# Edge counts by one-hot products: two sets of lead slots taken in turn, the loop's chunk in the middle of a block, and no closing product

## Chip, cores and metric

The program runs on one core of one Trainium2 chip. The metric is the device time of one execution in microseconds (us). Before the change the median of three runs is 7460.17 us (7450.98 to 7466.71).

## What is computed

The reference is a chain of eight layers (four graph layers, four feed-forward layers with experts) over a graph of 3125 nodes with 53125 edges. The layer `L2_gnn` applies three graph attention convolutions, and all three walk the same edges:

```python
edge_index = jnp.stack([src, dst])          # (2, 53125)
loop = jnp.arange(N)                        # N = 625, self loops of the first 625 nodes
src = jnp.concatenate([edge_index[0], loop])
dst = jnp.concatenate([edge_index[1], loop])
def gat_conv(x, src, dst, W, a_src, a_dst, b):
    h = x @ W
    alpha = leaky_relu((h @ a_src)[src] + (h @ a_dst)[dst], 0.2)
    ex = jnp.exp(alpha - segment_max(alpha, dst)[dst])
    w = ex / (segment_sum(ex, dst)[dst] + 1e-16)
    return segment_sum(h[src] * w[:, None], dst) + b
```

The kernel turns this into dense work: it first writes a matrix of how often each edge (destination, source) occurs, the self loops included, and the three convolutions read that matrix. The stage that the change touches, `count_edges`, makes this matrix of 3125 x 3125 small whole numbers once.

## The kernel before

The edges are sorted by destination and lie in the memory as 425 chunks of 125 edges. The 3125 destinations are cut into 125 blocks of 25 (`BLOCKS`). For each block a small table in memory (`block_chunks`) says which chunk is its first, how many rounds of its loop it needs beyond four, and how many rounds the blocks before it had. `block_of` (L144) reads two words of it into registers on each engine that asks, checks them, and takes them apart.

A chunk's edges are counted as a product of two 0/1 matrices in bf16. `low` (125 edges x 125) marks the source's place within its tile of 125 nodes. `cell` (125 edges x 625) marks the pair of destination within the block (25) and source tile (25). VectorE (DVE) makes both by comparing a row of numbers with a value per edge, and TensorE (PE) adds `low`-transposed times `cell` into PSUM, in two halves of 325 and 300 columns (`HALVES`), so two matmuls with one weight load each per chunk.

The queues in the stage, each written out by hand with loops at run time:

- **DVE** per block: waits until the products of the fourth lead chunk of the block before are done (`used[LEAD - 1]`, L710), makes the `low` of four lead chunks in one operation (L711), their four `cell` (L705, called from L713), then in a loop (L715) a fifth `low` (L717) and `cell` into a slot of their own, after `used[LEAD]`. There is one set of slots, five in all.
- **PE** per block (`products`, L730): reads the table, waits for a free accumulator (`block_kept`, L734), for the `low` (L735), and for each `cell` (`ready`, L725); ten matmuls (L727), the last two in the loop of L738; then two closing matmuls of 13 and 12 columns (L743) that end the sums. In the blocks of the first five source tiles these two also add the self loops, in the other 100 blocks they multiply by zeros (`none16`). They release `block_done`.
- **ACT** per block: two copies out of PSUM into `turned` (L775), then `block_kept`. The accumulator has two turns, so PE may be two blocks ahead of it.
- After each five blocks (a step, 25 in all; one tile of 125 destinations) PE transposes `turned` in 25 transposes (L751, `turns`), which stand behind the first block of the next step; ACT copies them to `total` (L783), once the store before has landed (`stored`, L780), and SyncE (SP) stores them (L800). SP's queue first holds stores of zeros for the expert layers (L796), which have nothing to do with the counts but go through the same queue ahead of the first store.

How a wait is attached decides what it holds up. A wait on a register instruction holds the engine's sequencer, which reads the program. A wait on a weight load holds that load, while the sequencer goes on.

Of the kernel before, what the change touches and what calls it, by code (L numbers as in the profile page):

```python
# [19 lines left out]
BF16 = mybir.dt.bfloat16  # L20
# [3 lines left out]
ALU = mybir.AluOpType  # L24
# [5 lines left out]
P = 125  # L30
T = N // P
# [6 lines left out]
BLK = 25  # L38
# [7 lines left out]
LEAD = 4  # L46
# [62 lines left out]
def tile(t):  # L109
    return bass.ds(t, 1)  # L110
# [533 lines left out]
HALVES = ((0, 13), (13, 12))  # L644
# [3 lines left out]
def count_edges(nc, g, counts, expert_rows):  # L648

    with Phase(nc) as ph:  # L650
# [4 lines left out]
        lo = ph.sb("lo", [P, CH + PAD])  # L655
        key = ph.sb("key", [P, CH + PAD])
        base_i = ph.sb("base_i", [P, BLOCKS], I32)
        base = ph.sb("base", [P, BLOCKS])
        ident16 = ph.sb("ident16", [P, P], BF16)
        none16 = ph.sb("none16", [P, BLK], BF16)  # L660
        low = ph.sb("low", [P, LEAD + 1, P], BF16)
        cell = ph.sb("cell", [P, LEAD + 1, BLK, T], BF16)
        turned = ph.sb("turned", [P, T, P])
        total = ph.sb("total", [P, N], U16)
        acc = ph.psum("acc", [P, 2, 2, 512])
# [2 lines left out]
        setup = ph.sem("setup")  # L668
        ready = ph.sem("ready")
        low_ready = ph.sem("low_ready")  # L670
        used = [ph.sem(f"used{k}") for k in range(LEAD + 1)]
        block_done = ph.sem("block_done")
        block_kept = ph.sem("block_kept")
        flip_ready = ph.sem("flip_ready")
        flip_kept = ph.sem("flip_kept")
        zeroed = ph.sem("zeroed")
        stored = ph.sem("stored")
        block = ph.block()
        SETUP = 10

        @block.gpsimd
        def _(pool):
            pool.iota(base_i[:], pattern=[[BLK * T, BLOCKS]], base=0, channel_multiplier=0).then_inc(based, 1)

        @block.vector
        def _(dve):
            then = Steps(dve, setup)
            then(dve.tensor_copy(ident16[:], g.ident[0:P, 0:P]))
            then(dve.memset(none16[:], 0.0))
            then(dve.tensor_copy(srcf[:], g.src[:]))  # L690
            then(dve.tensor_scalar(scaled[:], srcf[:], 4195.0, None, ALU.mult))
            then(dve.tensor_copy(hi_i[:], scaled[:]))
            then(dve.tensor_scalar(hi_i[:], hi_i[:], 19, None, ALU.arith_shift_right))
            then(dve.tensor_copy(hi[:], hi_i[:]))
            then(dve.scalar_tensor_tensor(out=lo[:], in0=hi[:], scalar=-float(P), in1=srcf[:], op0=ALU.mult, op1=ALU.add))
            then(dve.scalar_tensor_tensor(out=key[:], in0=g.dstf[:], scalar=float(T), in1=hi[:], op0=ALU.mult, op1=ALU.add))
            dve.wait_ge(based, 1)
            then(dve.tensor_copy(base[:], base_i[:]))
            for k in range(LEAD + 1):
                dve.sem_inc(used[k], 1)  # L700
            dve.sem_inc(block_kept, 2)
            dve.sem_inc(flip_kept, 4)

            def cells(b, k, c):
                dve.tensor_scalar(cell[:, k].rearrange("p d h -> p (d h)"), g.iota[:, 0:BLK * T], base[:, tile(b)], key[:, chunk_at(nc, c)],  # L705
                                  ALU.add, ALU.is_equal).then_inc(ready, 1)

            with dve.Fori(0, BLOCKS) as b:
                first, rounds, before = g.block_of(dve, b)
                dve.wait_ge(used[LEAD - 1], b + 1)  # L710
                dve.tensor_tensor(low[:, 0:LEAD], g.iota[:, 0:P].unsqueeze(1).to_broadcast([P, LEAD, P]),  # L711
                                  lo[:, chunk_at(nc, first, LEAD)].unsqueeze(2).to_broadcast([P, LEAD, P]), ALU.is_equal).then_inc(low_ready, 1)
                for k in range(LEAD):  # L713
                    cells(b, k, first + k)
                with dve.Fori(0, rounds) as i:  # L715
                    dve.wait_ge(used[LEAD], before + i + 1)
                    dve.tensor_scalar(low[:, LEAD], g.iota[:, 0:P], lo[:, chunk_at(nc, first + i + LEAD)], None, ALU.is_equal).then_inc(low_ready, 1)  # L717
                    cells(b, LEAD, first + i + LEAD)

        @block.tensor  # L720
        def _(pe):
            pe.wait_ge(setup, SETUP)

            def add(at, v, k, start=False):
                pe.wait_ge(ready, v + 1)  # L725
                for h, (d, n) in enumerate(HALVES):
                    last = pe.matmul(at[:, h, 0:n * T], low[:, k], cell[:, k, d:d + n].rearrange("p d h -> p (d h)"), start=start, stop=False)  # L727
                last.then_inc(used[k], 1)

            def products(j, s, loops):  # L730
                b = j * TB + s
                _, rounds, before = g.block_of(pe, b)
                at = acc[:, turn_of(nc, b)].rearrange("p a s n -> p (a s) n")
                pe.wait_ge(block_kept, b + 1)  # L734
                pe.wait_ge(low_ready, before + b + 1)  # L735
                for k in range(LEAD):
                    add(at, before + b * LEAD + k, k, start=(k == 0))
                with pe.Fori(0, rounds) as i:  # L738
                    pe.wait_ge(low_ready, before + b + i + 2)
                    add(at, before + b * LEAD + i + LEAD, LEAD)  # L740
                for h, (d, n) in enumerate(HALVES):
                    own = at[:, h, 0:n * T].rearrange("p (d h) -> p d h", h=T)[:, :, tile(j)].rearrange("p d h -> p (d h)")
                    last = pe.matmul(own, ident16[:], ident16[:, s * BLK + d:s * BLK + d + n] if loops else none16[:, 0:n], start=False, stop=True)  # L743
                last.then_inc(block_done, 1)

            def turns(j):
                pe.wait_ge(block_kept, (j + 1) * TB + 2)
                for f, (a, e) in enumerate(FLIPS):
                    pe.wait_ge(flip_kept, j * len(FLIPS) + f + 1)
                    for h in range(a, e):  # L750
                        last = pe.transpose(flip[:, f % 4, (h - a) * P:(h - a + 1) * P], turned[:, h], g.ident[0:P, 0:P])  # L751
                    last.then_inc(flip_ready, 1)

            def step(j, loops):
                products(j + 1, 0, loops)
                turns(j)
                for s in range(1, TB):
                    products(j + 1, s, loops)

            for s in range(TB):  # L760
                products(0, s, True)
            with pe.Fori(0, LOOPED - 1) as j:
                step(j, True)
            with pe.Fori(LOOPED - 1, T - 1) as j:
                step(j, False)
            turns(T - 1)

        @block.scalar
        def _(act):
            def keeps(j):  # L770
                for s in range(TB):
                    b = j * TB + s
                    act.wait_ge(block_done, b + 1)
                    for h, (d, n) in enumerate(HALVES):
                        last = act.activation(turned[:, :, s * BLK + d:s * BLK + d + n].rearrange("p h d -> p d h"),  # L775
                                              acc[:, turn_of(nc, b), h, 0:n * T].rearrange("p a (d h) -> p (a d) h", h=T), ACT.Copy)
                    last.then_inc(block_kept, 1)

            def lays(j):
                act.wait_ge(stored, j * 16 + 16)  # L780
                for f, (a, e) in enumerate(FLIPS):
                    act.wait_ge(flip_ready, j * len(FLIPS) + f + 1)
                    act.activation(total[:, a * P:e * P], flip[:, f % 4, 0:(e - a) * P], ACT.Copy).then_inc(flip_kept, 1)  # L783

            keeps(0)
            with act.Fori(0, T - 1) as j:
                lays(j)
                keeps(j + 1)
            lays(T - 1)
# [1778 lines left out]
```

## Time and profile before

| what | value |
|---|---|
| median of the runs | 7460.17 us |
| the profiled execution | 7463.49 us, of it the span 7461.9 us |
| busy over the whole span | PE 66%, PE weight loads 55%, DVE 37%, ACT 29%, POOL 34% |
| stage `count_edges` | 1002 to 1646 us of the span |
| in it, from 1132 us on | the blocks after the wait for the first store |

An "x" with a number in a row is a count of instructions. A time in brackets in a row of the timeline is how long the engine had been idle, and behind the arrow is what the profile takes as the release.
### The profile page before, as it was taken

The numbers are of one execution on the slowest core, as the hardware profiler recorded it, in microseconds if no ns is written. First come the engines' busy times: TensorE is split into PE (matmuls) and PEld (weight loads), VectorE is DVE, ScalarE is ACT, GpSimd is POOL, SyncE is SP. The second block draws the span as 40 slices with busy tenths as digits, with TensorE's granted clock in tenths as the row PEclk, the third lists the DMA queues.
The fourth block names the chain that finished last, engine by engine and source line by source line (L and its number), as shares of the span: only waits on it lengthen the run. The fifth ranks groups of instructions, "written<-read, shape, count | busy, mean of one in ns | idle before, by whom it ended". The sixth has DMA issues, their size and how long they took to land. (4 is left out here: it accounts for less than half of the span.)

```text
span 7461.9 us, 101616 instructions
## 1 busy us (share of the span) xinstructions
PE 4927.4 (66%) x23535; PEld 4080.2 (55%) x23536; DVE 2771.5 (37%) x5663; ACT 2158.8 (29%) x4741; POOL 2543.0 (34%) x2089
## 2 busy tenths in 40 slices
PE   3666635552626666685998989739946665776646
PEld 2555525542415554374886868638825554455535
DVE  4444435551032223102886959610022222122243
ACT  1000004442511112242665656525411112111132
POOL 2667700003057772111000000030037774477700
PEclk7777768885956667897998989869956666566668
DMA  2333320002223331031111101022113332233300
GB/s 80 82 81 85 82 88 38 34 33 59 78 69 85 85 85 31 17 111 57 50 43 49 57 36 56 20 81 79 45 50 80 85 85 50 62 85 85 80 13 19
DMA packets 360433, 465.18 MB, mean 62 GB/s; under 512 B 191533, under 2 KB 275292, under 8 KB 360348
## 3 DMA queue, kind: packets, MB, share of 16 engines
q0 software_dynamic: 262016, 293.64, 15.5%
q1 hardware_dynamic: 80262, 152.80, 5.9%
q10 hardware_dynamic: 18070, 17.79, 0.8%
q8 instruction: 31, 0.51, 0.0%
q14 instruction: 54, 0.44, 0.0%
HBM read 377.73 MB, written 84.20 MB: 62 GB/s over the span
## 5 line engine op out<-in xcount | busy, mean ns | idle before, releaser
L605 POOL DMA_INDIRECT p_message<-node_table,p_index x1275 | 1554.4, 1219 | 736.8 <-ACT p_index L597 505.7
L639 PE MATMUL p_acc<-p_spread,p_message 125*128 125x160 f32 x5100 | 1349.0, 424 | 652.9 <-DMA p_message<-node_table,p_index 358.8
L639 PEld LDWEIGHTS p_acc<-p_spread,p_message 125*128 125x128 f32 x5100 | 1095.7, 275 | 906.9 <-issue 831.5
L2158 PE MATMUL p_acc<-p_H,p_eT 125*125 125x256 f32 x3750 | 823.6, 378 | 0.0
L1131 POOL IOTA p_order_i<- 125x200 int32 x3 | 1.1, 374 | 2365.0 <-SPq L78 2365.0
L2158 PEld LDWEIGHTS p_acc<-p_H,p_eT 125*125 125x125 f32 x3750 | 695.3, 187 | 106.0
L597 ACT COPY p_index<-src_col 125x1 int32 x1275 | 240.1, 191 | 1682.5 <-PE p_acc L639 1641.5
L888 POOL DMA_INDIRECT p_message<-edge_table,p_index x425 | 582.2, 1370 | 253.0 <-issue 253.0
L625 DVE TENSOR_TENSOR AT<-AT,p_acc 128x320 f32 x75 | 36.6, 488 | 1317.1 <-PE p_acc L639 1317.1
L619 DVE TENSOR_SCALAR p_spread<-node_number,dst_value,edge_weight_col 125x160 f32 x1275 | 396.2, 386 | 196.8 <-issue 196.8
L1079 PE MATMUL p_acc<-p_message,p_spread 125*125 125x260 f32 x1666 | 426.1, 422 | 59.4 <-DVE p_message L1007 59.4
L1439 PE MATMUL p_up<-p_xT,p_w1s 128*128 128x125 f32 x3056 | 392.9, 287 | 97.4 <-ACT p_xT L1474 71.1
L1439 PEld LDWEIGHTS p_up<-p_xT,p_w1s 128*128 128x128 f32 x3056 | 379.0, 201 | 129.8 <-ACT p_xT L1474 67.3
L1079 PEld LDWEIGHTS p_acc<-p_message,p_spread 125*125 125x125 f32 x1666 | 348.2, 211 | 129.2 <-issue 61.4
L727 PE MATMUL p_acc<-p_cell,p_low 125*125 125x325 bf16 x1250 | 239.7, 346 | 256.6 <-DVE p_cell L705 172.9
L1494 DVE TENSOR_TENSOR p_rows_out<-p_down,p_b2s 125x256 f32<-125x256 f32 x136 | 57.8, 425 | 919.9 <-PE p_down L1448 844.7
L1448 PE MATMUL p_down<-p_w2s,p_hid 128*125 128x256 f32 x1528 | 365.7, 389 | 3.4 <-ACT p_hid L1479 2.3
L481 PE MATMUL p_turned<-identity,p_slot 125*128 125x125 f32 x400 | 86.5, 364 | 408.2 <-DVE p_slot L449 403.4
L1479 ACT ACTIVATE p_hid<-p_up,p_b1s 128x125 f32<-128x125 f32 x764 | 273.4, 366 | 241.0 <-PE p_up L1439 197.9
L727 PEld LDWEIGHTS p_acc<-p_cell,p_low 125*125 125x125 bf16 x1250 | 182.6, 156 | 284.1 <-issue 229.9
L2081 ACT ACTIVATE p_eT<-p_turned 125x500 f32<-125x500 f32 (+1 forms) x525 | 251.3, 539 | 203.5 <-PE p_turned L2151 186.8
L1448 PEld LDWEIGHTS p_down<-p_w2s,p_hid 128*125 128x125 f32 x1528 | 283.0, 193 | 45.7 <-ACT p_hid L1479 7.8
(399 smaller groups left out, 6704.9 us busy)
## 6 DMA issues: line engine op xcount, KB each, us to landing
p_count<-edge_counts SPq DMA_DIRECT2D x75, 762.9 KB
p_message<-node_table,p_index POOLq DMA_INDIRECT x1275, 4.1
edge_counts<-p_total SPq DMA_DIRECT2D x25, 762.9 KB
p_rows_in<-dealt ACTq DMA_DIRECT2D x139, 125.0 KB
made<-p_rows_out SPq DMA_DIRECT2D x136, 125.0 KB
p_w1s<-in_L_ffn_W POOLq DMA_DIRECT2D x16, 1024.0 KB
p_dst_all<-dst_row SPq DMA_DIRECT2D x26, 531.2 KB, 5.7
p_w2s<-in_L_ffn_Wd POOLq DMA_DIRECT2D x8, 1024.0 KB
```

Of the source, the lines that this page charges most:

```text
L597: act.copy(index[:, k:k + 1], g.src[:, bass.ds(r * R_CH + k, 1)]).then_inc(index_ready, 1)
L605: pool.indirect_dma_start(message[:, k, :], None, table, bass.IndirectOffsetOnAxis(ap=index[:, k:k + 1], axis=0)).then_inc(message_ready[k ...
L619: dve.tensor_scalar(spread[:, k], g.iota[:, window], g.dstf[:, bass.ds(r * R_CH + k, 1)], g.weight[:, bass.ds(r * R_CH + k, 1)], ALU.is_eq ...
L639: last = pe.matmul(acc[:, h, 0:WIN], message[:, k, h * 128:(h + 1) * 128], spread[:, k], start=(k == 0), stop=(k == R_CH - 1))
L727: last = pe.matmul(at[:, h, 0:n * T], low[:, k], cell[:, k, d:d + n].rearrange("p d h -> p (d h)"), start=start, stop=False)
L888: pool.indirect_dma_start(message[:, m, k, :], None, table, bass.IndirectOffsetOnAxis(ap=index[:, m, k:k + 1], axis=0)).then_inc(landed[m] ...
L1079: last = pe.matmul(at, spread[:, k], message[:, m, k], start=(k == 0), stop=(k == R_CH - 1))
L1439: last = pe.matmul(up[:, c % 4, 0:UN], w1s[:, s, h, c * 128:(c + 1) * 128], xT[:, h], start=(h == 0), stop=(h == KH - 1))
L1448: last = pe.matmul(down[:, a, 0:C], hid[:, c, a * P:(a + 1) * P], w2s[:, s, c], start=(c == 0), stop=(c == HC - 1))
L1479: act.activation(hid[:, c], up[:, c % 4, 0:UN], ACT.Gelu, bias=b1s[:, s, c:c + 1]).then_inc(hid_ready, 1)
L2081: act.activation(eT[:, r % 4, 0:n], turned[:, r % 4, 0:n * P].rearrange("p (a n) -> p a n", a=n), ACT.Copy).then_inc(run_kept, 1)
L2158: last = pe.matmul(acc[:, s, 0:C], eT[:, r % 4, a % 4], H[:, a, 0:C], start=(a == 0), stop=(a == T - 1))
```

## The change

DVE gets two whole sets of four lead slots, and block b uses set b mod 2. It waits only for the end of block b - 2 (`block_used`). The slot of the loop's chunk stays single (`low_more`, `cell_more`, `more_used`). The order within a block changes on both engines: lead chunk 0, then the loop's chunk, then lead chunks 1 to 3. The last product of lead chunk 3 carries `stop=True` and releases `block_used`, for which ACT now waits too. The closing matmuls with zeros go; the self loops are added behind lead chunk 0, in the blocks that have them.

```diff
-        none16 = ph.sb("none16", [P, BLK], BF16)
-        low = ph.sb("low", [P, LEAD + 1, P], BF16)
-        cell = ph.sb("cell", [P, LEAD + 1, BLK, T], BF16)
+        low = ph.sb("low", [P, 2, LEAD, P], BF16)
+        low_more = ph.sb("low_more", [P, P], BF16)
+        cell = ph.sb("cell", [P, 2, LEAD, BLK * T], BF16)
+        cell_more = ph.sb("cell_more", [P, BLK * T], BF16)
...
-                dve.wait_ge(used[LEAD - 1], b + 1)
-                dve.tensor_tensor(low[:, 0:LEAD], g.iota[:, 0:P].unsqueeze(1).to_broadcast([P, LEAD, P]),
+                mine = turn_of(nc, b)
+                dve.wait_ge(block_used, b + 1)
+                dve.tensor_tensor(low[:, mine].rearrange("p a k n -> p (a k) n"), g.iota[:, 0:P].unsqueeze(1).to_broadcast([P, LEAD, P]),
                                   lo[:, chunk_at(nc, first, LEAD)].unsqueeze(2).to_broadcast([P, LEAD, P]), ALU.is_equal).then_inc(low_ready, 1)
-                for k in range(LEAD):
-                    cells(b, k, first + k)
+                cells(cell[:, mine, 0].rearrange("p a n -> p (a n)"), b, first)
                 with dve.Fori(0, rounds) as i:
-                    dve.wait_ge(used[LEAD], before + i + 1)
+                    dve.wait_ge(more_used, before + i + 1)
...
+                for k in range(1, LEAD):
+                    cells(cell[:, mine, k].rearrange("p a n -> p (a n)"), b, first + k)
...
-            def add(at, v, k, start=False):
+            def add(at, v, left, right, start=False, stop=False):
                 pe.wait_ge(ready, v + 1)
                 for h, (d, n) in enumerate(HALVES):
-                    last = pe.matmul(at[:, h, 0:n * T], low[:, k], cell[:, k, d:d + n].rearrange("p d h -> p (d h)"), start=start, stop=False)
-                last.then_inc(used[k], 1)
+                    last = pe.matmul(at[:, h, 0:n * T], left, right[:, d * T:(d + n) * T], start=start, stop=stop)
+                return last
...
-                for k in range(LEAD):
-                    add(at, before + b * LEAD + k, k, start=(k == 0))
+                v = before + b * LEAD
+                add(at, v, left[:, 0], right[:, 0], start=True)
+                if loops:
+                    for h, (d, n) in enumerate(HALVES):
+                        own = at[:, h, 0:n * T].rearrange("p (d h) -> p d h", h=T)[:, :, tile(j)].rearrange("p d h -> p (d h)")
+                        pe.matmul(own, ident16[:], ident16[:, s * BLK + d:s * BLK + d + n], start=False, stop=False)
                 with pe.Fori(0, rounds) as i:
                     pe.wait_ge(low_ready, before + b + i + 2)
-                    add(at, before + b * LEAD + i + LEAD, LEAD)
-                for h, (d, n) in enumerate(HALVES):
...
+                    add(at, v + i + 1, low_more[:], cell_more[:]).then_inc(more_used, 1)
+                for k in range(1, LEAD):
+                    last = add(at, v + rounds + k, left[:, k], right[:, k], stop=(k == LEAD - 1))
+                last.then_inc(block_used, 1)
```

Three places show how it moves instructions. In these lists ISA is a register instruction (FUSED_REGOPS or a check), REGISTER_ALU a short one; a MATMUL stands for its weight load as well; moves of a constant and waits alone are not listed.

PE, a block without self loops, from its first wait on, before:

```order
L735 ISA
L725 ISA
L727 ISA
L727 MATMUL p_acc<-p_cell,p_low 125x325
L727 ISA
L727 MATMUL p_acc<-p_cell,p_low 125x300
L725 REGISTER_ALU
L727 MATMUL p_acc<-p_cell,p_low 125x325
L727 MATMUL p_acc<-p_cell,p_low 125x300
```

(the last three lines follow twice more), and the same place in the change, lead chunk 0 and the start of the loop:

```order
L739 ISA
L726 ISA
L728 ISA x2
L728 MATMUL p_acc<-p_cell,p_low 125x325
L728 ISA
L728 MATMUL p_acc<-p_cell,p_low 125x300
L746 UNCONDITIONAL_BRANCH
L746 ISA
L726 ISA
L728 MATMUL p_acc<-p_cell_more,p_low_more 125x325
L728 MATMUL p_acc<-p_cell_more,p_low_more 125x300
```

Chunk 0 has one register instruction more, and the loop's two matmuls moved up behind it.

PE, from the end of the loop to the next block's table read, before:

```order
L738 ISA
L738 COMPARE_AND_BRANCH
L743 ISA
L743 MATMUL p_acc<-p_none,p_ident 125x13
L743 ISA
L743 MATMUL p_acc<-p_none,p_ident 125x12
L146 ISA
```

and in the change, of which the five lines from the REGISTER_ALU on stand twice before L146:

```order
L746 ISA
L746 COMPARE_AND_BRANCH
L726 ISA
L728 ISA
L728 MATMUL p_acc<-p_cell,p_low 125x325
L728 ISA
L728 MATMUL p_acc<-p_cell,p_low 125x300
L726 REGISTER_ALU
L728 ISA
L728 MATMUL p_acc<-p_cell,p_low 125x325
L728 ISA
L728 MATMUL p_acc<-p_cell,p_low 125x300
```

The closing pair is gone, and each matmul of lead chunks 1 to 3 has a register instruction ahead of it that it did not have.

DVE, one block, before:

```order
L711 ISA
L711 TENSOR_TENSOR p_low<-node_number,p_lo 125x500
L705 ISA
L705 TENSOR_SCALAR p_cell<-node_number,p_base,p_key 125x625
L705 ISA
L705 TENSOR_SCALAR p_cell<-node_number,p_base,p_key 125x625
L705 ISA
L705 TENSOR_SCALAR p_cell<-node_number,p_base,p_key 125x625
```

and in the change:

```order
L711 ISA
L711 REGISTER_ALU
L711 TENSOR_TENSOR p_low<-node_number,p_lo 125x500
L705 ISA
L705 TENSOR_SCALAR p_cell<-node_number,p_base,p_key 125x625
L714 UNCONDITIONAL_BRANCH
L714 ISA
L716 ISA
L716 TENSOR_SCALAR p_low_more<-node_number,p_lo 125x125
L705 REGISTER_ALU
L705 TENSOR_SCALAR p_cell_more<-node_number,p_base,p_key 125x625
```

DVE has one short register instruction more, and its loop stands behind the first `cell`; the other three `cell` follow the loop.

## Rows read from the trace of the kernel before

**Rows 1.** Groups by line, 1002 to 1646 us: busy us, mean ns | idle before

```profile
L705 DVE TENSOR_SCALAR p_cell<-node_number,p_base,p_key 125x625 bf16<-125x625 int16 x625 | 242.7, 442 | 0.0
L727 PEld LDWEIGHTS p_acc<-p_cell,p_low 125*125 125x125 bf16 x1250 | 182.6, 156 | 284.1 <-issue 229.9 <-DVE p_low L711 29.2 <-DVE p_cell L705 15.3
...
L711 DVE TENSOR_TENSOR p_low<-node_number,p_lo 125x500 bf16<-125x500 int16 x125 | 84.9, 679 | 313.6 <-PE p_acc L727 297.2 <-issue 16.4
```

**Rows 2.** Waits, 1002 to 1646 us: us in total, times, longest

```profile
PE p_acc L727 <- DVE p_cell L705: 172.9, 73, 28.8
...
ACT p_total L783 <- DMA edge_counts<-p_total: 76.5, 1, 76.5
```

**Rows 3.** Timeline of one block, full clock: start us, us, line, idle before

```profile
1315.67 0.27 PEld L743 LDWEIGHTS p_acc<-p_none,p_ident 125*125 125x125 bf16 x2
...
1315.88 0.68 DVE L711 TENSOR_TENSOR p_low<-node_number,p_lo 125x500 bf16<-125x500 int16 x1 [2.15 <-PE p_acc L727]
...
1316.47 1.50 DVE L705 TENSOR_SCALAR p_cell<-node_number,p_base,p_key 125x625 bf16<-125x625 int16 x4
1317.74 1.27 PEld L727 LDWEIGHTS p_acc<-p_cell,p_low 125*125 125x125 bf16 x10 [1.81 <-issue]
...
1318.05 0.44 DVE L705 TENSOR_SCALAR p_cell<-node_number,p_base,p_key 125x625 bf16<-125x625 int16 x1
1319.02 0.27 PEld L743 LDWEIGHTS p_acc<-p_none,p_ident 125*125 125x125 bf16 x2
```

**Rows 4.** PE's sequencer by line, 1315.6 to 1319.0: ns min/median/max, first and last start

```profile
L146 PEldq FUSED_REGOPS  x2: 48/102/157, 1315.7 to 1316.2; - x2
L146 PEldq TENSOR_LOAD <-block_chunks x1: 315/315/315, 1315.8 to 1315.8; - x1
...
L147 PEldq TENSOR_LOAD <-block_chunks x1: 302/302/302, 1316.6 to 1316.6; - x1
...
L725 PEldq ALU_OP  x3: 32/32/32, 1317.9 to 1318.1; - x3
...
L727 PEldq FUSED_REGOPS  x2: 52/77/102, 1317.6 to 1317.8; - x2
...
L738 PEldq FUSED_REGOPS  x2: 47/60/73, 1318.3 to 1318.6; - x2
...
L743 PEldq FUSED_REGOPS  x3: 56/56/56, 1315.6 to 1319.0; - x3
```

**Rows 5.** Windows of single steps and of 21 steps: us, busy by engine, clock

```profile
1144.40:1165.40 21.00, 11.07 (x88) 10.41 (x86) 13.06 (x36) 9.77 (x17) 0.00 (x0) 1.00 0.10 37
...
1322.60:1346.00 23.40, 14.43 (x88) 12.74 (x86) 13.04 (x35) 10.10 (x17) 0.00 (x0) 0.85 0.09 33
1144.40:1615.70 471.30, 278.85 (x1788) 253.45 (x1786) 274.50 (x735) 207.40 (x357) 0.00 (x0) 0.88 0.09 35
```

**Rows 6.** PE's sequencer elsewhere: register instructions with more register operations

```profile
L762 PEldq FUSED_REGOPS  x4: 68/70/73, 1026.5 to 1165.7; - x4
...
L1079 PEldq FUSED_REGOPS  x49: 86/96/108, 165.3 to 963.2; - x49
```

**Rows 7.** Windows of a full-clock and a low-clock step, the transposes of L751 alone

```profile
1144.40:1165.40 21.00, 2.99 (x25) 2.80 (x25) 1.00 0.10 37
1322.60:1346.00 23.40, 4.46 (x25) 4.34 (x25) 0.85 0.09 33
```

**Rows 8.** Timeline around a block at the low clock, and the block after it

```profile
1336.81 2.37 PEld L727 LDWEIGHTS p_acc<-p_cell,p_low 125*125 125x125 bf16 x10 [3.31 <-issue]
...
1342.02 0.19 PEld L727 LDWEIGHTS p_acc<-p_cell,p_low 125*125 125x125 bf16 x2 [0.33 <-DVE p_cell L705]
```

**Rows 9.** DVE's sequencer: L711 and L705 of this stage, L449 of another

```profile
L711 DVEq FUSED_REGOPS  x125: 103/103/103, 1001.5 to 1634.3; - x125
...
L705 DVEq FUSED_REGOPS  x500: 57/57/57, 1001.7 to 1634.9; - x167
...
L449 DVEq FUSED_REGOPS  x200: 93/93/104, 52.0 to 7187.9; - x100
```

**Rows 10.** Groups by line from 1132 us on: how many blocks are left

```profile
L711 DVE TENSOR_TENSOR p_low<-node_number,p_lo 125x500 bf16<-125x500 int16 x113 | 76.8, 679 | 286.7 <-PE p_acc L727 286.7
```

More of the change, by code:

```diff
@@ L670, in count_edges @@
         low_ready = ph.sem("low_ready")
-        used = [ph.sem(f"used{k}") for k in range(LEAD + 1)]
-        block_done = ph.sem("block_done")
+        block_used = ph.sem("block_used")
+        more_used = ph.sem("more_used")
         block_kept = ph.sem("block_kept")
@@ L678, in count_edges @@
         block = ph.block()
-        SETUP = 10
+        SETUP = 9
         @block.gpsimd
@@ L688, in _ @@
             then(dve.tensor_copy(ident16[:], g.ident[0:P, 0:P]))
-            then(dve.memset(none16[:], 0.0))
             then(dve.tensor_copy(srcf[:], g.src[:]))
@@ L698, in _, with cells @@
             then(dve.tensor_copy(base[:], base_i[:]))
-            for k in range(LEAD + 1):
-                dve.sem_inc(used[k], 1)
+            dve.sem_inc(block_used, 2)
+            dve.sem_inc(more_used, 1)
             dve.sem_inc(block_kept, 2)
             dve.sem_inc(flip_kept, 4)
-            def cells(b, k, c):
-                dve.tensor_scalar(cell[:, k].rearrange("p d h -> p (d h)"), g.iota[:, 0:BLK * T], base[:, tile(b)], key[:, chunk_at(nc, c)],
-                                  ALU.add, ALU.is_equal).then_inc(ready, 1)
+            def cells(out, b, c):
+                dve.tensor_scalar(out, g.iota[:, 0:BLK * T], base[:, tile(b)], key[:, chunk_at(nc, c)], ALU.add, ALU.is_equal).then_inc(ready, 1)
             with dve.Fori(0, BLOCKS) as b:
                 first, rounds, before = g.block_of(dve, b)
-                dve.wait_ge(used[LEAD - 1], b + 1)
-                dve.tensor_tensor(low[:, 0:LEAD], g.iota[:, 0:P].unsqueeze(1).to_broadcast([P, LEAD, P]),
+                mine = turn_of(nc, b)
+                dve.wait_ge(block_used, b + 1)
+                dve.tensor_tensor(low[:, mine].rearrange("p a k n -> p (a k) n"), g.iota[:, 0:P].unsqueeze(1).to_broadcast([P, LEAD, P]),
                                   lo[:, chunk_at(nc, first, LEAD)].unsqueeze(2).to_broadcast([P, LEAD, P]), ALU.is_equal).then_inc(low_ready, 1)
-                for k in range(LEAD):
-                    cells(b, k, first + k)
+                cells(cell[:, mine, 0].rearrange("p a n -> p (a n)"), b, first)
                 with dve.Fori(0, rounds) as i:
-                    dve.wait_ge(used[LEAD], before + i + 1)
-                    dve.tensor_scalar(low[:, LEAD], g.iota[:, 0:P], lo[:, chunk_at(nc, first + i + LEAD)], None, ALU.is_equal).then_inc(low_ready, 1)
-                    cells(b, LEAD, first + i + LEAD)
+                    dve.wait_ge(more_used, before + i + 1)
+                    dve.tensor_scalar(low_more[:], g.iota[:, 0:P], lo[:, chunk_at(nc, first + i + LEAD)], None, ALU.is_equal).then_inc(low_ready, 1)
+                    cells(cell_more[:], b, first + i + LEAD)
+                for k in range(1, LEAD):
+                    cells(cell[:, mine, k].rearrange("p a n -> p (a n)"), b, first + k)
         @block.tensor
@@ L732, in products @@
                 _, rounds, before = g.block_of(pe, b)
-                at = acc[:, turn_of(nc, b)].rearrange("p a s n -> p (a s) n")
+                mine = turn_of(nc, b)
+                at = acc[:, mine].rearrange("p a s n -> p (a s) n")
+                left = low[:, mine].rearrange("p a k n -> p (a k) n")
+                right = cell[:, mine].rearrange("p a k n -> p (a k) n")
                 pe.wait_ge(block_kept, b + 1)
                 pe.wait_ge(low_ready, before + b + 1)
-                for k in range(LEAD):
-                    add(at, before + b * LEAD + k, k, start=(k == 0))
+                v = before + b * LEAD
[4 more added lines that the diff above has]
+                        pe.matmul(own, ident16[:], ident16[:, s * BLK + d:s * BLK + d + n], start=False, stop=False)
                 with pe.Fori(0, rounds) as i:
                     pe.wait_ge(low_ready, before + b + i + 2)
-                    add(at, before + b * LEAD + i + LEAD, LEAD)
-                for h, (d, n) in enumerate(HALVES):
-                    own = at[:, h, 0:n * T].rearrange("p (d h) -> p d h", h=T)[:, :, tile(j)].rearrange("p d h -> p (d h)")
-                    last = pe.matmul(own, ident16[:], ident16[:, s * BLK + d:s * BLK + d + n] if loops else none16[:, 0:n], start=False, stop=True)
-                last.then_inc(block_done, 1)
+                    add(at, v + i + 1, low_more[:], cell_more[:]).then_inc(more_used, 1)
+                for k in range(1, LEAD):
+                    last = add(at, v + rounds + k, left[:, k], right[:, k], stop=(k == LEAD - 1))
+                last.then_inc(block_used, 1)
             def turns(j):
@@ L772, in keeps @@
                     b = j * TB + s
-                    act.wait_ge(block_done, b + 1)
+                    act.wait_ge(block_used, b + 3)
                     for h, (d, n) in enumerate(HALVES):
```

## The prediction

> **What bounds the kernel now.** Only one stage is touched, so I read that stage and leave the other 6800 us alone. The groups by line come first. In 644 us DVE's two main groups are busy 327.6 us, the weight loads of PE's products 182.6 us, and both stand idle about 300 us ahead of them, each apparently waiting for the other: DVE's L711 waits 297.2 us for PE's L727 [rows 1], and the waits charge 172.9 us of PE's L727 to DVE's `cell` [rows 2]. That picture invites a second set of slots. It must be checked on one block.
>
> In the timeline of a block [rows 3] DVE starts at 1315.88. The first `cell` begins at 1316.47 and takes 0.44 us, so it is ready at 1316.91. PE's first weight load starts at 1317.74, 0.8 us later. The fourth `cell` is ready at 1316.47 + 1.50 = 1317.97, and at 0.127 us per load PE needs it about 0.76 us after 1317.74. The fifth is ready at 1318.05 + 0.44 = 1318.49, and eight loads are through at 1318.76. So DVE is not what PE waits for here. The row of that load says "issue" for its 1.81 us of idle.
>
> PE's sequencer shows what it is [rows 4]. From one L743 to the next is 1319.02 - 1315.67 = 3.35 us. In it stand 23 sequencer instructions: 11 ahead of the products (both table reads with their register work and checks, L734, L735, the first L725), two of L727, three short L725, and around and behind the loop a move, L738, L725, L738, the branch and two of L743. Their own durations (the two reads of the table 0.315 and 0.302 us, two checks of the value read some 157 ns each, the 102 of L727, the 73 of L738, the other seventeen 18 to 67 ns) sum to about 1.78 us. The other 1.57 us, spread over 23, is 0.068 us each: what it takes to go to the next instruction, the handing over of matmuls included. Nothing in the chain stands still: the starts of L146, L725, L727, L738 and L743 follow each other through the whole block. **In a full-clock block PE's sequencer is the bound**, and neither the array nor DVE is.
>
> A step of five blocks and one set of transposes takes 21.00 us at full clock, 23.4 us where the granted clock is partly at the lower of its two levels (1.2 instead of 2.4 GHz), and 471.3 / 21 = 22.44 us in the mean [rows 5]. At low clock ten weight loads take 2.37 instead of 1.27 us, which is more than the sequencer needs for them. The block after it then does wait for DVE: 0.33 us ahead of its last loads [rows 8]. These are the places where the two sets of slots can give something.
>
> Before 1132 us the stage does not depend on PE: ACT waits 76.5 us for the first store [rows 2], and PE with it, because that store stands behind the zeros in SP's queue. PE's extra work there shortens this wait. From 1132 us on 113 blocks begin on DVE, and PE has one more in work [rows 10], so 114 count.
>
> **The change, part by part.** *Two sets of slots, PE.* The address of a lead slot now depends on b mod 2. Before, only the accumulator's address did, and it was worked out once (two L727). Now chunk 0 has three register instructions, and each of chunks 1 to 3 has two, one per matmul; the wait for `ready` of chunk 1 adds the register `rounds`, so a short L725 becomes a longer one with a division. Out go two L743 and one short L725. Net five instructions more: 5 x 0.068 = 0.34 us. Their own time: three at chunk 0 of some 115, 60 and 75 ns instead of 102 and 52, +0.10 us; six later ones, 3 x (75 + 56) = 0.39 us; the division, 0.075 us as L738's 73; minus 2 x 0.056 + 0.032 = 0.14 us. That is +0.42 us. The wide instruction that sets a weight and a moving address has no row here. It lies between L743's 56 [rows 4] and L1079's 96 [rows 6]; I take 75, next to L762's 70 [rows 6]. Sum 0.76 us per block. With 56 for the wide ones it is 0.34 + 0.31 = 0.65; with the 108 of L1079's longest [rows 6] it is 0.87. On 114 blocks: +87 us, between +74 and +99.
>
> *The closing pair.* In the sum above it is gone. In blocks with self loops it stays, behind chunk 0: 25 blocks, 14 of them after 1132 us, 2 x (0.056 + 0.068) = 0.25 us each, **+3.5 us**. On the array it costs and gives nothing, since 12 or 10 loads of 0.13 us are less than the sequencer's time.
>
> *What it relieves.* The excess of a mean step over a full-clock one is 22.44 - 21.00 = 1.44 us. Of the 2.4 us in a 23.4 us step the slower transposes are 4.46 - 2.99 = 1.47 us [rows 7], and they stay. The rest is weight loads at low clock and the wait for DVE behind them. With the sequencer at 2.2 us for a block's products, ten loads of 2.37 us [rows 8] hardly show, and DVE is a block ahead. I give it two thirds of the excess, 1.0 us, on 22.8 steps (114 / 5): **-23 us**, between 0 and -33.
>
> *DVE.* One short register instruction more, and wider ones: L711 from 103 to about 140, each lead `cell` from 57 towards the 93 of L449 [rows 9]. Its block takes at most the 3.35 us that it takes now, and 0.11 + 0.04 + 4 x 0.036 = 0.29 us more makes 3.64, under PE's 3.35 + 0.76 = 4.11. Its cover is that PE is slower; without it, this would be a bound of 3.64. Queued behind its wait for `more_used` are three `cell`, which PE needs a full block later.
>
> *Waits that now hold PE's sequencer.* `ready` of chunks 1 to 3 moves from a weight load to a register instruction, and behind it the next block's table read is queued. With DVE nearly a block ahead it is met on arrival: 0. *ACT* is released by the last product instead of the closing one, *SP* has a store per 25 instead of 22.4 us, one memset fewer: 0.
>
> The sum against the profiled execution: 7463.5 + 87 + 3.5 - 23 = 7531 us. That execution lies 3.3 us above the median of the runs, so on the median's scale **7527 us**, 0.9% slower; by the bounds +44 (74 + 3.5 - 33) to +103 (99 + 3.5 - 0), 7504 to 7563.
>
> **A rule against this.** The gap in rows 3 is filled by register work, one instruction after another, and the matmuls behind a register instruction start only when it is through. The Trainium skill, "Advanced Engine Details and Errata", section "Sequencer Loop", says that other engine instructions can be read and queued while a control instruction is executed. If that held here, the added register instructions would lie beside the loads and cost nothing. This trace does not bear it out: L743's two register instructions and the table read follow each other without a matmul slipping ahead.
>
> **Rivals.** *A: faster.* The added register work lies beside the array's work and costs nothing, for instance because the sequencer in truth stood still somewhere in my 0.068 us, waiting for the array or for DVE. Then only the closing pair goes, 100 blocks x 0.25 us = -25 us, and the relief of 23 us comes on top: 7412 us (the rule above would give the same). Its place is the register instruction ahead of a matmul. It decides once the net addition per block is under (23 - 3.5) / 114 = 0.17 us. For it: the 172.9 us charged to DVE. Against it: in rows 3 that charge is a race that DVE had won by 0.8 us. 0.12.
>
> *B: no change.* Half of the added work hides and relief eats the rest, 7450 to 7475 us. It needs two errors at once. 0.05.
>
> *C: slower still.* The waits on the sequencer bite: DVE's loop chunk has one slot as before, and where DVE is held by a slow table read, PE now stands with its sequencer and reads its own table late. At 0.3 us per block, as after the low-clock block of rows 8, that is 114 x 0.3 = +34: 7561 us, up to 7580. 0.11.
>
> *D: the change does not free DVE*, since `more_used` ties it to the block before. That alters the relief, not the sign: without relief 7550 us, inside my range.
>
> **Numbers.** My forecast with D has 0.72, C 0.11, A 0.12, B 0.05. The range from 7480 to 7572 us holds nearly all of the forecast and most of C, about 0.8. About 0.2% (15 us) is what a measurement of this kernel can tell from no change. Faster is A, 0.12; same is B, 0.05; slower the rest, 0.83.
>
> **What would show it.** In the profile after: a step at full clock of 24.5 to 25 us (5 x 0.76 more), no longer 21.0; a full-clock block of about 4.1 us; six register instructions per block on L728 behind the loop, of some 75 and 56 ns; idle of the weight loads still ending in "issue"; DVE's L711 starting well before PE ends the block before, and waiting for more than 0.5 us per block at L711 or ahead of `low_more`; steps at low clock nearer to those at full clock. If full-clock steps come out at 20 us or less, the sequencer was not the bound and A holds. If PE's loads of chunks 1 to 3 show idle ended by `cell`, it is C.

## The result and the profile after

The changed kernel takes 7554.8 us in the median of four runs (7552.03 to 7556.45), against 7460.25 us before: ratio 1.0126, interval 1.0111 to 1.0141, so some 94 us slower. The profiled execution took 7556.45 us, its span 7554.8 us, 92.9 us more than before. The forecast was 7527 us, the range 7480 to 7572 us. The direction, the cause and the size of a block were right; the time is 28 us over the forecast, and one term of the sum failed.

The extra time lies in `count_edges`: its last transposes end at 1736.5 us instead of 1644.8 us. Ahead of the first store hardly anything is lost: ACT still waits for it, 71.5 us instead of 76.5 [rows 2].

Four of the waits between 1002 and 1738 us, in the profile after (engine, line, what for: us in total, times, longest):

```profile
DVE p_low_more L716 <- PE p_acc L728: 185.5, 92, 70.9
...
PE p_acc L728 <- issue: 138.2, 76, 3.6
...
ACT p_total L790 <- DMA edge_counts<-p_total: 71.5, 1, 71.5
...
PE p_acc L728 <- DVE p_cell L705: 65.6, 26, 28.7
```

and one line of the same view before, which goes with [rows 2]:

```profile
PE p_acc L727 <- issue: 27.4, 24, 1.4
```

The change does what it says. What the page charges PE's products with waiting for `cell` fell from 172.9 us [rows 2] to 65.6 us, 28.7 us of that in a single wait. DVE now waits ahead of its loop slot for PE. But the idle time of the products did not go away, it changed its name: "issue" grew from 27.4 to 138.2 us. In the nineteen steps that are compared below, PE's first load of a chunk before the change began within 0.3 us of the end of that chunk's `cell` in 6 to 22 of 95 blocks, depending on the chunk. So the charge held for the smaller part of the blocks only, and the kernel is slower although it went. After the change the closest load begins 2.5 us after its `cell` is ready.

Timeline of one block after, from its first load to that of the next, with the granted clock at its lower level (start us, us, line, idle before), which answers [rows 3]:

```profile
1434.57 0.33 PEld L728 LDWEIGHTS p_acc<-p_cell,p_low 125*125 x2 [1.72 <-issue]
...
1434.88 0.68 DVE L711 TENSOR_TENSOR p_low<-node_number,p_lo 125x500 int16 x1 [1.30 <-issue]
1435.07 0.31 PEld L728 LDWEIGHTS p_acc<-p_cell_more,p_low_more 125*125 125x125 bf16 x2 [0.17 <-issue]
...
1435.67 1.33 PEld L728 LDWEIGHTS p_acc<-p_cell,p_low 125*125 x6 [0.29 <-issue]
...
1438.75 0.33 PEld L728 LDWEIGHTS p_acc<-p_cell,p_low 125*125 x2 [1.75 <-issue]
```

From block to block it is 1438.75 - 1434.57 = 4.18 us. The loads stand in three short bursts with gaps between them, and every gap ends in "issue". DVE starts on block b + 1 at 1434.88, while PE has hardly begun block b.

The sequencers' instructions after (ns min/median/max), the first four of PE from 1435.9 to 1440.1 us, which is one period, the last two of DVE over the whole stage; they answer [rows 4] and [rows 9]:

```profile
L146 PEldq TENSOR_LOAD <-block_chunks x1: 302/302/302, 1436.7 to 1436.7; - x1
...
L147 PEldq TENSOR_LOAD <-block_chunks x1: 303/303/303, 1437.5 to 1437.5; - x1
...
L726 PEldq FUSED_REGOPS  x3: 41/41/133, 1438.3 to 1439.5; - x3
...
L728 PEldq FUSED_REGOPS  x10: 51/74/126, 1435.9 to 1440.1; - x10
...
L711 DVEq FUSED_REGOPS  x125: 177/179/195, 1002.1 to 1722.2; - x125
...
L705 DVEq FUSED_REGOPS  x500: 93/93/105, 1002.4 to 1724.4; - x167
```

The wide instruction ahead of a matmul has a median of 74 ns (75 was taken), the first of a block 126 (115 was taken), and L726 with the division 133, where 75 was taken. DVE's `cell` has 93, as forecast. From the L728 ahead of one block to the same one of the next (1434.27 to 1438.41) stand 28 sequencer instructions where there were 23, and they follow each other without a hole: 2.26 us are their own, 0.067 us each go between them.

Nineteen steps of before, then of after, each first with all engines (the clock is the last number but two) and then with the transposes alone. A line of the first kind has, behind the us of the stretch, PE, its loads, DVE, ACT and POOL; they answer [rows 5] and [rows 7]:

```profile
1169.30:1596.30 427.00, 253.44 (x1617) 230.43 (x1616) 248.50 (x666) 187.58 (x323) 0.00 (x0) 0.87 0.09 35
1169.30:1596.30 427.00, 67.16 (x476) 64.29 (x476) 0.87 0.09 35
```

```profile
1181.00:1681.90 500.90, 334.02 (x1435) 239.28 (x1435) 256.90 (x666) 188.90 (x323) 0.00 (x0) 0.63 0.08 30
1181.00:1681.90 500.90, 73.73 (x476) 74.78 (x477) 0.63 0.08 30
```

A step went from 427.0 / 19 = 22.47 us to 26.36 us, 3.89 us more. The granted clock in it fell from 0.87 to 0.63: mostly the upper of the two levels before, mostly the lower now. The transposes of a step take 73.73 / 19 = 3.88 us instead of 3.53. On 22.8 steps 3.89 us are 89 us; the pair that stays in blocks with self loops was put at 3.5 us more, together 92 of the span's 93 us.

Of the growth, 0.8 us per block is the block itself. Between the first loads of two neighbouring blocks the shortest distance in the nineteen steps grew from 3.33 to 4.12 us, from 3.74 to 4.53 between the fourth and the fifth block behind the transposes, and from 4.72 to 5.51 between the first and the second. The sign that the prediction gave first, a step at full clock of 24.5 to 25 us, could not show: after the change no such step exists. Of 72 of these distances 53 lie at the lower level from end to end, and none at the upper one. From 1272.0 to 1287.4 us, blocks alone, the granted clock is 0.50; over the transposes that follow, to 1291.3 us, it is 0.74, so it rises while they run.

### The profile page after: what moved, and what is told of

Same layout as the page of the kernel before. It is cut to its first block and busy times, and to the rows that moved or that the text cites. A ratio compares the mean times of both kernels' runs of the same rounds, so it can differ in the third digit from the quotient of the medians.

```text
span 7554.8 us, 101977 instructions
## 1 busy us (share of the span) xinstructions
PE 5035.1 (67%) x23335; PEld 4094.3 (54%) x23336; DVE 2780.2 (37%) x5662; ACT 2159.4 (29%) x4741; POOL 2540.7 (34%) x2089
## 5 line engine op out<-in xcount | busy, mean ns | idle before, releaser
L728 PE MATMUL p_acc<-p_cell,p_low 125*125 (+1 forms) x1000 | 301.7, 446 | 247.7 <-issue 138.2
L728 PEld LDWEIGHTS p_acc<-p_cell,p_low 125*125 (+1 forms) x1000 | 177.6, 185 | 353.5 <-issue 288.9
```

What stands on the lines that cost most here:

```text
L728: last = pe.matmul(at[:, h, 0:n * T], left, right[:, d * T:(d + n) * T], start=start, stop=stop)
```

## The experiments

Ratios are against the kernel before in the same batch of runs: 7445.84 us for the first four experiments, 7464.19 us for the last four. "Step" is the mean of nineteen steps from the windows of its trace, "transposes" what they take per step. The windows come from single executions, and the kernel before differs by some 18 us from batch to batch, so a step of one batch may be off against one of another by up to 0.8 us.

| kernel | median us | ratio (interval) | step us | transposes us | clock |
|---|---|---|---|---|---|
| changed kernel | 7554.8 | 1.0126 (1.0111 to 1.0141) | 26.36 | 3.88 | 0.63 |
| e1_pe_waits | 7524.16 | 1.0098 (1.0081 to 1.0114) | 26.26 | 3.99 | 0.71 |
| e3_one_set | 7507.4 | 1.0078 (1.0062 to 1.0095) | 25.02 | 3.56 | 0.64 |
| e4_static_sets | 7427.86 | 0.9977 (0.9966 to 0.9989) | 21.35 | 3.46 | 0.80 |
| e7_sets_alone | 7544.73 | 1.0129 (1.0112 to 1.0146) | 26.78 | 3.94 | 0.70 |
| e6_filler | 7555.68 | 1.0127 (1.0110 to 1.0144) | 26.39 | 3.53 | 0.78 |
| e5_static_one_read | 7408.1 | 0.9928 (0.9911 to 0.9944) | 19.90 | 3.76 | 0.84 |
| e10_one_read_both | 7373.22 | 0.9879 (0.9863 to 0.9896) | 18.39 | 3.61 | 0.90 |
| e11_one_read_both_filler | 7385.79 | 0.9892 (0.9876 to 0.9909) | 18.66 | 3.30 | 0.97 |

**Waits that are met, on PE's sequencer.**

```diff
-                pe.wait_ge(low_ready, before + b + 1)
+                for _ in range(10):
+                    pe.wait_ge(low_ready, before + b + 1)
```

> Edit: the kernel before, with the wait for the low of a block written ten times in a row on PE, which are five more wait instructions on PE's sequencer per block; each is met long before it is reached. Theory S (PE's sequencer is the bound of a block): an instruction of some 0.05 us and 0.068 us to go on, five of them 0.55 to 0.6 us per block, on the 114 blocks behind the first store +65 us: 7525 us; a full-clock step of about 23.8 us instead of 21.0. Rival D (DVE and the slots are the bound, PE's sequencer has slack): waits that are met cost nothing, 7460 us, steps as before.

The ratio puts it at 7533 us on the scale of 7460: theory S, and nothing for D. The ten waits of the code stand as five more instructions per block in the trace. They do no work and never have to wait for anything, so this test changes the least:

```profile
L736 PEldq EVENT_SEMAPHORE  x475: 51/51/51, 1180.6 to 1672.4; - x159
```

They are 95 blocks times five, of 51 ns each, in nineteen steps. A block can be that much longer only if the sequencer is its bound. Their price is 5 x (51 + some 57 ns to go to the next instruction) = 0.54 us per block, 2.7 us per step, and the step grew by 3.8 us. With it the clock fell from 0.87 to 0.71 though the array does the same work, and the transposes cost 0.46 us more. The 0.6 us that is then left is not explained; half of it lies behind the first block after the transposes, whose distance to the next grew from 4.72 to 5.58 us at its shortest. The profile also overstates this kernel: its four executions took 7512, 7514, 7534 and 7535 us, with a granted clock over the whole program of 0.760, 0.759, 0.751 and 0.751, and the one with 7535 is the one shown. By the medians the growth is 78 us on 22.8 steps, 3.4 us per step.

**The two sets alone.**

```diff
-        low = ph.sb("low", [P, LEAD + 1, P], BF16)
-        cell = ph.sb("cell", [P, LEAD + 1, BLK, T], BF16)
+        low = ph.sb("low", [P, 2, LEAD + 1, P], BF16)
+        cell = ph.sb("cell", [P, 2, LEAD + 1, BLK * T], BF16)
...
+                mine = turn_of(nc, b)
...
+                    add(at, before + b * LEAD + k, k, left[:, k], right[:, k], start=(k == 0))
```

> Edit: the kernel before with two sets of lead slots by b mod 2 and nothing else: old order, closing product kept, a release per slot kept. Theory S: seven more register instructions on PE per block and wider ones, 0.97 us per block, +110 us less what DVE's freedom relieves: 7555 to 7575 us, a full-clock block of 4.3 us. Rival D: the second set removes waits for DVE, at most 7460 us.

7556 us on the scale of 7460, in the range of theory S. The second set by itself costs as much as the whole change. The new order and the missing closing pair together add nothing to the loss, and bring nothing that the medians can tell from zero. In the traces a block is shorter with them: the shortest distance is 4.27 us here and 4.12 in the changed kernel, for two register instructions fewer.

**One set, new order.**

```diff
-                dve.wait_ge(block_used, b + 1)
+                dve.wait_ge(block_used, b + 2)
...
-                left = low[:, mine].rearrange("p a k n -> p (a k) n")
-                right = cell[:, mine].rearrange("p a k n -> p (a k) n")
+                left = low
+                right = cell
```

> Edit: the changed kernel with a single set of lead slots (compile-time addresses), DVE waiting for the end of the block before; the new order and the missing closing product stay. Theory S: PE's sequencer needs about 3.15 us per block, but DVE can start only at the end of a block, and its chain (low 0.68, cell 0, low and cell of the loop, three cells, then PE's last loads) is some 3.6 us, which now bounds: step near 22.5 at full clock, 7470 to 7500 us, clearly faster than the changed kernel's 7555. Rival D (the two sets are what carries the change): without them it is slower than the changed kernel, over 7555 us.

It is faster than the changed kernel, which D excludes, but slower than forecast: 7518 us on the scale of 7460. The chain through DVE was put at 3.6 us and is 4.3. Its timeline:

```profile
1339.14 0.68 DVE L710 TENSOR_TENSOR p_low<-node_number,p_lo 125x500 bf16<-125x500 int16 x1 [3.02 <-PE p_acc L727]
1339.73 0.44 DVE L705 TENSOR_SCALAR p_cell<-node_number,p_base,p_key 125x625 bf16<-125x625 int16 x1
...
1340.37 0.31 PEld L727 LDWEIGHTS p_acc<-p_cell,p_low 125*125 125x125 bf16 x2 [1.93 <-issue]
...
1340.81 0.37 PEld L727 LDWEIGHTS p_acc<-p_cell_more,p_low_more 125*125 125x125 bf16 x2
...
1341.29 1.45 PEld L727 LDWEIGHTS p_acc<-p_cell,p_low 125*125 125x125 bf16 x6
1341.47 1.77 PE L727 MATMUL p_acc<-p_cell,p_low 125*125 125x325 bf16 x6
...
1343.43 0.68 DVE L710 TENSOR_TENSOR p_low<-node_number,p_lo 125x500 bf16<-125x500 int16 x1 [1.69 <-PE p_acc L727]
```

From one L710 to the next is 1343.43 - 1339.14 = 4.29 us at the low clock. `low` and the first `cell` take until 1340.17, PE's first load follows 0.20 us later, the ten loads then stand almost without a gap (0.13 us) and the last product ends at 1343.24, and 0.19 us later DVE starts again: 1.03 + 0.20 + 2.87 + 0.19. Two thirds of the chain are PE's ten products at the low clock, which the 3.6 us, a sum over DVE's operations, had not counted so; DVE's other `cell` lie beside them. So the new order does make DVE the partner of a real chain when there is one set: the last product is now the release, where the old kernel released DVE ahead of the loop's chunk and the closing pair. With this order one set costs more than the short block of e4 below, which has three; with the old one a second set was not needed.

**Sets picked at compile time.**

```diff
+SET_OF = (0, 1, 0, 1, 2)
...
-        low = ph.sb("low", [P, 2, LEAD, P], BF16)
+        low = ph.sb("low", [P, 3, LEAD, P], BF16)
...
-            with dve.Fori(0, BLOCKS) as b:
+            with dve.Fori(0, T) as j:
+                for s in range(TB):
+                    makes(j * TB + s, SET_OF[s])
...
-                left = low[:, mine].rearrange("p a k n -> p (a k) n")
-                right = cell[:, mine].rearrange("p a k n -> p (a k) n")
+                left = low[:, SET_OF[s]]
+                right = cell[:, SET_OF[s]]
```

> Edit: the changed kernel with three sets of lead slots picked at compile time by the block's place in its step (0, 1, 0, 1, 2), DVE's loop written out five times for it; order, closing and all waits as in the change, so DVE is as free as there. It takes away seven register instructions on PE per block. Theory S: a full-clock block falls from 4.15 to about 3.15 us, a step from over 25 to 20 to 21 us, 7420 to 7440 us, faster than both kernels. Rival D (something else of the change costs: the order, the waits, DVE): it stays near 7555 us.

This separates the idea from its price. DVE is as free as in the change and order and closing are the same; only the addresses are known when the program is built, for which there is a third set, and DVE's loop is written out five times. The block, in its timeline:

```profile
1268.98 0.31 PEld L732 LDWEIGHTS p_acc<-p_cell,p_low 125*125 125x125 bf16 x2 [0.94 <-issue]
...
1272.13 0.26 PEld L732 LDWEIGHTS p_acc<-p_cell,p_low 125*125 125x125 bf16 x2 [0.94 <-issue]
```

3.15 us, as forecast, against 4.18 with addresses from registers. The step falls by 5.01 us, to 21.35, of which 0.42 are the transposes; the rest is 0.92 us per block. The kernel is faster than both: 0.2% under the one before, 7443 us on the scale of 7460. The forecast of 7420 to 7440 was a few us too good.

**Six idle matmuls per block, to keep the array busy.**

```diff
+                at_fill = at[:, 0, 350:350 + P]
+                for _ in range(6):
+                    pe.matmul(at_fill, ident16[:], ident16[:], start=True, stop=True)
```

> Edit: the changed kernel with six more matmuls of 125 columns (weights and moving operand the identity) into unused columns of the block's PSUM bank ahead of each block's products; their output is read by nobody. They cost PE's sequencer one register instruction and a little, some 0.16 us per block, +18 us on 114 blocks, and add 0.8 us of array work per block. Theory S1 (what is missing against the forecast is that the slower sequencer leaves the array so idle that the clock is granted low for most of a step, and the transposes pay for it): the clock goes up, the transposes of a step take 3.0 instead of 4.4 us, a step loses 1.2 us, -27 us: together about 7535 to 7550 us. Rival S2 (the clock has nothing to do with how busy the array is): low clock as before, the full +18 us: 7565 to 7575 us.

Neither time came: 7555 us, what the change itself takes. The mechanism of S1 is there. The granted clock rose from 0.63 to 0.78 and the transposes fell from 3.88 to 3.53 us per step, with nothing changed but matmuls whose result nobody reads. But the step is 26.39 against 26.36 us: the 0.35 us that the transposes gave were spent on the six matmuls and their address. S1 had hoped for transposes of 3.0 us, and the clock was not up to that. S2, that clock and use of the array are unrelated, is refuted by the clock, and its 7565 to 7575 us did not come either.

**One read of the table per block, on PE, then on DVE too.**

```diff
-                _, rounds, before = g.block_of(pe, b)
+                after = chunks_before(b + 1)
+                rounds = nc.s_assert_within(after - before, 1, CH, skip_runtime_bounds_check_because="a block has one round at least")
```

> Edit: e4_static_sets, and PE reads one word of the table per block instead of two: the count of rounds is the difference of two neighbouring words of the running sum, of which it has the first from the block before. Theory S: PE's sequencer sheds one table read with its register work and check, about 0.75 us, in four of five blocks; a block falls from 3.3 towards 2.5 us on PE, and DVE's own sequencer (about 3.0 us per block) becomes the bound; step 17.5 to 19 us, 7350 to 7385 us. Rival D (PE's sequencer is not the bound in e4): 7425 us as e4.

```diff
-                first, rounds, before = g.block_of(dve, b)
+                both = dve.value_load(g.blocks[0:1, 0, tile(b)], min_val=FIRSTS, max_val=FIRSTS * FIRSTS - 1)
+                first, rounds = both % FIRSTS, both // FIRSTS
...
+                return before + rounds
```

> Edit: e5_static_one_read, and DVE too reads one word of the table per block instead of two, adding up the rounds within a step itself. Theory S: if DVE's sequencer bounds e5, this takes 0.6 to 0.8 us per block off it, and PE's with the transposes bounds again: step 16.5 to 17.5 us, 7320 to 7350 us, at least 15 us under e5. Rival: DVE does not bound e5, and this is the same as e5.

Both go the way of theory S, by less than forecast: 7406 and 7370 us on the scale of 7460, where 7350 to 7385 and 7320 to 7350 stood. In the first, DVE's own pace shows in two L711 in a row (timeline):

```profile
1339.07 0.68 DVE L711 TENSOR_TENSOR p_low<-node_number,p_lo 125x500 bf16<-125x500 int16 x1 [2.34 <-PE p_acc L735]
...
1340.74 0.19 PEld L735 LDWEIGHTS p_acc<-p_cell_more,p_low_more 125*125 125x125 bf16 x2 [0.18 <-DVE p_cell_more L706]
...
1342.20 0.68 DVE L711 TENSOR_TENSOR p_low<-node_number,p_lo 125x500 bf16<-125x500 int16 x1 [0.52 <-issue]
```

3.13 us, and now PE's loads do wait for DVE's `cell_more`. The first load of a chunk begins within 0.3 us of the end of its `cell` in 23 to 38 of 95 blocks, depending on the chunk. Taking a table read off DVE as well brought 1.5 us per step and 36 us in all, so DVE was the bound in a part of these blocks. In the last kernel a PE block is

```profile
1336.18 0.29 PEld L738 LDWEIGHTS p_acc<-p_cell,p_low 125*125 125x125 bf16 x2 [1.33 <-issue]
...
1338.76 0.26 PEld L738 LDWEIGHTS p_acc<-p_cell,p_low 125*125 125x125 bf16 x2 [0.98 <-issue]
```

2.58 us long. This is the best version found: ratio 0.9879, 91 us under the kernel before and about 184 us under the changed one. Whether the further sets of slots are worth having in it was not run; for them speaks the chain of 4.29 us that one set has in this order (e3), against blocks of 2.58. Nor was the old kernel run with one table read per block, so how much of the 91 us needs the change at all is open.

**The best version with the idle matmuls.**

> Edit: e10_one_read_both with the six matmuls of e6_filler ahead of each block. At full clock the 16 weight loads of a block take 2.2 us, under the sequencer's 2.5, so they cost 0.16 us per block of sequencer time (+18 us) and give back what low clock costs in e10 (at most 1.5 us per step, -34 us). Theory S1: 0 to 20 us faster than e10. Rival S2: 18 us or more slower than e10.

The clock went to 0.97 and the transposes to 3.30 us, but the step from 18.39 to 18.66 us. The median is 13 us above e10's; the two intervals overlap, so it is at least no gain. S1's 0 to 20 us faster did not come. In both kernels where it was tried (e6, e11) buying clock with matmuls did not pay.

Not tried, besides the two just named: the change with DVE alone taking its sets by b mod 2, and a way to keep the clock up that costs the sequencer nothing.

## Why the prediction came out as it did

**The bound.** That PE's sequencer sets a block was the core of the argument, read from one block against the charges of the waits. Shown: five met waits of 51 ns lengthen the blocks, by 0.54 us where a block is shortest (3.34 to 3.88, e1), and taking the address work off gives 0.9 to 1.0 us per block back (e4).

**The address work, 0.76 us per block, +87 us.** About right. The blocks grew by 0.8 us at their shortest, which is 4.0 us per step. The wide instructions measured 74 ns for 75, the surplus is L726 with its division, 133 ns where 75 was taken. Over 114 blocks that is some 5 us more than the term. e7 shows that the second set alone has this price.

**The closing pair, +3.5 us for the blocks with self loops.** Not measured by itself. The span leaves 92.9 - 88.7 = 4.2 us for it and for all that lies outside the steps.

**The relief, -23 us. This is the step that failed.** It took two thirds of what a mean step had over a full-clock one, 1.0 of 1.44 us. What is left of it is 4.0 - 3.89 = 0.1 us per step, -2.5 us, and with the address work 5 us dearer that makes up most of the 28 us. The argument went wrong in the assumption under it: it held the granted clock fixed and only let the slower sequencer cover for the loads. The slower sequencer also spreads the array's work over more time, and the clock followed, 0.87 to 0.63. The missing closing pair seems to have its part in that: e7, which keeps it, has 0.70 at a longer step. In the blocks that hardly shows, as forecast: at the low clock a block takes 4.18 us, no more than the sequencer needs. The transposes are another matter. They come 25 in a row, take 2.99 us at the upper level and 4.46 where it was partly the lower [rows 7], and went from 3.53 to 3.88 us per step. With the 0.1 us as the balance, about 0.45 us of the relief did come, and 0.35 us were paid back there. That the clock follows how busy the array is kept is shown from both sides: e1 adds nothing but waits and the clock falls to 0.71, e6 adds nothing but matmuls and it rises to 0.78. What the transposes pay does not follow from a step's mean clock alone: e3 has 0.64 and 3.56 us, e7 0.70 and 3.94. It hangs on the level while they run: in the changed kernel a set of them took 2.95 us with a mean clock of 0.98 over it, and 4.58 us with 0.62.

**DVE.** Under PE's pace, as forecast, and ahead by most of a block: a chunk's `cell` is ready about 3.2 us before its first load. L711's register instruction came to 179 ns where 140 was taken, with no effect on the time.

**Waits on the sequencer, and the first store.** No cost, as forecast: a wait on the sequencer would stand under no engine's name, but in the nineteen steps the closest load begins 2.5 us after its `cell` is ready, and the extra time ahead of 1132 us shortened ACT's wait by 5 us.

**The rivals.** A (faster) is out by e1 alone. B would have needed half of the work hidden; none was. C, slower by waits on DVE, gave nearly the measured time, 7561 us, but by a mechanism that these 2.5 us exclude; the measured time lies as near to its figure as it does only because the relief failed. The rule of the Trainium skill, "Advanced Engine Details and Errata", section "Sequencer Loop", that engine instructions can be read and queued while a control instruction is executed, would have led to A. The runs do not bear it out for register instructions: each added one shows in the block with its own duration and some 0.06 us more. The reason that the prediction gave from rows 3, that no matmul slips ahead of L743's register instructions, could not decide this, since they stand in that order in the program anyway; the waits of e1 do.

## What to carry to other kernels

Before giving two engines a second buffer because each seems to wait for the other, list one period of the sequencer of the slower one. If its instructions follow each other without a hole, a wait charged to the other engine is for the most part a race already won, and a buffer picked by a register adds register instructions (here seven for ten matmuls) to the very resource that is short. Unrolling the loop until the buffers have fixed addresses gives the freedom without the price (here 0.9 to 1.0 us per block), and here one table read fewer on each of the two engines took off another 73 us. When a change stretches the time over which the array's work is spread, expect the granted clock to fall, and charge that to the dense stretches elsewhere in the same loop.

## What the runs showed of the hardware that was not expected

The clock of the array followed small changes of the sequencer's pace. With the same matmuls per step the mean granted clock was 0.87 at 22.47 us per step and 0.71 at 26.26 us (e1, against the kernel before), and six idle matmuls per block moved it from 0.63 to 0.78. A register instruction with a division took 133 ns on PE (L726), against 74 ns for one that sets up two addresses.
